# Sharing four PSUM banks by an account of when they come free, and MLP projections in halves

### What does this kernel compute?

```python
def attn(q, k, v):                          # per sequence and head
    p = softmax(q @ k.T * HD ** -0.5)
    return p @ v
for layer in range(4):
    h = norm(x) * (1 + scale1) + shift1
    x = x + attn(h @ Wq, h @ Wk, h @ Wv) @ Wo + bo
    h = norm(x) * (1 + scale2) + shift2
    x = x + attn(h @ Wq2, ctx @ Wk2, ctx @ Wv2) @ Wo2 + bo2
    h = norm(x) * (1 + scale3) + shift3
    if layer == 2:
        a, gate = split(h @ W1 + b1)        # 128 -> 2 x 512
        x = x + (a * gelu(gate)) @ W2 + b2
    else:
        x = x + gelu(h @ W1 + b1) @ W2 + b2 # 128 -> 512 -> 128
```

### Which lines change?

`ring_places` no longer goes round the four banks. It keeps a rough clock and, for each bank, the time at which its last piece should have been read, from two tables of microseconds per kind of work (how long TensorE takes, how long until the reader is done). A piece takes the bank, or the two neighbouring banks, that come free first. The up projection of an MLP whose slot is narrow, and of every GLU, is cut in two halves in successive slots, and its down projection likewise by sequence of the pair. The gelus of a plain MLP all stand in the slot of the second half; those of a GLU go with their half. All up projections begin one slot sooner, in the slot of their norm's transposes. A plain MLP's half of two column blocks shares one bank, which counts as held until the gelus; the bank of a down projection in halves is held until the second half.

```diff
-START, END = -3, SLOTS + 7
+START, END = -3, SLOTS + 8
...
-def up_slot(i):
-    return attention_out_slot(i - PAIRS) + 3
+def up_slot(i, half=0):
+    at = attention_out_slot(i - PAIRS) + 2
+    return at + half if in_halves(i) else at
+
+
+def in_halves(i):
+    at = attention_out_slot(i - PAIRS) + 2
+    return GLU[layer_of(i)] or at in QUAD and is_narrow(QUAD[at][0])
+
+
+def gelu_slot(i, half):
+
+    return up_slot(i, half) if GLU[layer_of(i)] else up_slot(i, 1)
+
+
+def down_slot(i, b):
+    return up_slot(i, 1) + 1 + (b if in_halves(i) else 0)
...
 def norm_slot(i):
-    return up_slot(i) - 1 if is_mlp(i) else FIRST[i] - lead(i) - 1
+    return up_slot(i) if is_mlp(i) else FIRST[i] - lead(i) - 1
...
 def out_slot(i):
-    return up_slot(i) + 1 if is_mlp(i) else attention_out_slot(i)
...
+    return down_slot(i, NB - 1) if is_mlp(i) else attention_out_slot(i)
...
+LENGTH = {"mod": 1.2, "heads": 1.0, "heads8": 0.55, "turned": 0.3, "back8": 0.25, "ctx": 0.3, "ctx_norm": 0.3, "ctx_proj": 0.45,
+          "norm": 0.25, "qk": 0.87, "qk8": 0.87, "back": 0.45, "o8": 0.25, "v": 0.43, "v8": 0.45, "out": 1.8, "up": 0.9}
+TAKEN = {"mod": 1.5, "heads": 1.0, "heads8": 0.8, "turned": 1.2, "back8": 0.8, "ctx": 0.6, "ctx_norm": 0.8, "ctx_proj": 0.8,
+         "norm": 1.0, "qk": 1.6, "qk8": 1.3, "back": 0.9, "o8": 1.5, "v": 0.9, "v8": 1.5, "out": 1.5, "up": 2.5}
+WIDE_SCORES, NARROW_SCORES, NARROW_SLOT, HELD = 1.0, 0.6, 3.3, 1e9
...
 def ring_places():
...
-        nonlocal at
-        if at + banks > RING:
-            at = 0
-        places[key] = (at, [there[b] for b in range(at, at + banks)])
-        for b in range(at, at + banks):
-            there[b] = key
-        at = (at + banks) % RING
+        nonlocal now
+
+        at = min((range(r, r + banks) for r in range(RING + 1 - banks)), key=lambda some: max(free[r] for r in some))
+        places[key] = (at, [there[r] for r in at])
+        now = max([now] + [free[r] for r in at]) + LENGTH[key[0]]
+        for r in at:
+            there[r], free[r] = key, now + TAKEN[key[0]]
...
-        for i in outs_at(n) + down_at(n):
+        for i in outs_at(n):
             place(("out", i))
-        for i in up_at(n):
-            for u in range(F // up_group(i)):
-                place(("up", i, u))
+        for i, b in downs_at(n):
+            if b == 0:
+                place(("out", i))
+                hold(("out", i))
+            else:
+                now += LENGTH["out"] / NB
+                hold(("out", i), now + TAKEN["out"])
+        for i, half in ups_at(n):
+            for u in range(F // 2 if i in GLU_MLP else 1):
+                place(("up", i, half, u))
+            if i in PLAIN_MLP and half == 0:
+                hold(("up", i, 0, 0))
+            elif i in PLAIN_MLP:
+                hold(("up", i, 0, 0), now + TAKEN["up"])
+        if n in NARROW_NO:
+            now = max(now, began + NARROW_SLOT)
```

More of the change, by code:

```diff
@@ L98, in attention_out_slot @@
     return FIRST[i] + (QUADS + 1 if is_wide(i) else QUADS + 2)
-def up_slot(i):
-    return attention_out_slot(i - PAIRS) + 3
+def up_slot(i, half=0):
[8 more added lines that the diff above has]
+    return up_slot(i, 1) + 1 + (b if in_halves(i) else 0)
 def norm_slot(i):
-    return up_slot(i) - 1 if is_mlp(i) else FIRST[i] - lead(i) - 1
+    return up_slot(i) if is_mlp(i) else FIRST[i] - lead(i) - 1
 def out_slot(i):
-    return up_slot(i) + 1 if is_mlp(i) else attention_out_slot(i)
-def up_group(i):
-    return 1 if GLU[layer_of(i)] else 2
+    return down_slot(i, NB - 1) if is_mlp(i) else attention_out_slot(i)
 def norms_at(n):
@@ L139, in back8_at, with ups_at, gelus_at, downs_at @@
     return [i for i in NARROW_ITEMS if out_slot(i) == n]
-def up_at(n):
-    return [i for i in MLP_ITEMS if up_slot(i) == n]
-def down_at(n):
+def ups_at(n):
+    return [(i, half) for i in MLP_ITEMS for half in range(2) if up_slot(i, half) == n]
+def gelus_at(n):
+    return [(i, half) for i in MLP_ITEMS for half in range(2) if gelu_slot(i, half) == n]
+def downs_at(n):
+    return [(i, b) for i in MLP_ITEMS for b in range(NB) if down_slot(i, b) == n]
+def mlp_outs_at(n):
     return [i for i in MLP_ITEMS if out_slot(i) == n]
@@ L151, in outs_at @@
     return [i for i in ATT_ITEMS if out_slot(i) == n]
-OUT_ORDER = [i for n in range(START, END) for i in outs_at(n) + down_at(n)]
+OUT_ORDER = [i for n in range(START, END) for i in outs_at(n) + mlp_outs_at(n)]
 OUT_NO = numbered(OUT_ORDER)
@@ L169, with hold @@
 SCORE, RING_AT, RING = 0, 4, 4
+LENGTH = {"mod": 1.2, "heads": 1.0, "heads8": 0.55, "turned": 0.3, "back8": 0.25, "ctx": 0.3, "ctx_norm": 0.3, "ctx_proj": 0.45,
[3 more added lines that the diff above has]
+WIDE_SCORES, NARROW_SCORES, NARROW_SLOT, HELD = 1.0, 0.6, 3.3, 1e9
 def ring_places():
-    at, there, places = 0, [None] * RING, {}
+    there, free, places, now = [None] * RING, [0.0] * RING, {}, 0.0
     def place(key, banks=1):
-        nonlocal at
-        if at + banks > RING:
-            at = 0
-        places[key] = (at, [there[b] for b in range(at, at + banks)])
-        for b in range(at, at + banks):
-            there[b] = key
-        at = (at + banks) % RING
+        nonlocal now
[4 more added lines that the diff above has]
+            there[r], free[r] = key, now + TAKEN[key[0]]
+    def hold(key, until=HELD):
+        for r in places[key][0]:
+            free[r] = until
     place(("mod", 0))
     for n in range(START, END):
+        began = now
         if n - 2 in WIDE_NO:
@@ L191, in ring_places @@
             place(("heads8", n - 2))
+        if n in QUAD:
+            now += WIDE_SCORES if n in WIDE_NO else NARROW_SCORES
         if n - 1 in QUAD:
@@ L345, in ring, with ring_pair @@
         def ring(key):
-            return ps[:, RING_AT + PLACE[key][0], :]
+            return ps[:, RING_AT + PLACE[key][0][0], :]
+        def ring_pair(key):
+            at = RING_AT + PLACE[key][0][0]
+            return ps[:, at:at + 2, :]
         small_loaded = sem("small_loaded")
@@ L438, in taken @@
                 if i in GLU_MLP:
-                    return glu_ready, F * GLU_MLP[i] + key[2] + 1
-                return hidden_ready, F * PLAIN_MLP[i] + up_group(i) * (key[2] + 1)
+                    return glu_ready, F * GLU_MLP[i] + F // 2 * key[2] + key[3] + 1
+                return hidden_ready, F * PLAIN_MLP[i] + F // 2 * (key[2] + 1)
             if kind == "ctx":
@@ L606, in _ @@
                     normalize_ctx(CTX_SCALE_AT[n])
-                for i in outs_at(n) + down_at(n):
+                for i in outs_at(n) + mlp_outs_at(n):
                     if i + PAIRS < ITEMS:
@@ L653, in take_back, with gelu @@
                                ).then_inc(oT_ready, 1)
-            def gelu(i):
+            def gelu(i, half):
                 e, layer = MLP_ITEM[i], layer_of(i)
-                for f in range(F):
-                    act.wait_ge(up_projected, F * e + (f // up_group(i) + 1) * up_group(i))
+                for u in range(F // 2):
+                    f = F // 2 * half + u
+                    act.wait_ge(up_projected, F * e + (f + 1 if GLU[layer] else F // 2 * (half + 1)))
                     if f == 0 and e >= 2:
@@ L664, in gelu @@
                     bias = small_part("h_b")[:, at:at + 1]
-                    g = up_group(i)
                     if GLU[layer]:
-                        nc.scalar.activation(gate[e % 2][:, f, :], ring(("up", i, f))[:, W:2 * W], GELU[layer],
+                        nc.scalar.activation(gate[e % 2][:, f, :], ring(("up", i, half, u))[:, W:2 * W], GELU[layer],
                                              bias=bias).then_inc(gate_ready, 1)
                     else:
-                        nc.scalar.activation(hidden[e % 2][:, f, :], ring(("up", i, f // g))[:, f % g * W:(f % g + 1) * W], GELU[layer],
+                        nc.scalar.activation(hidden[e % 2][:, f, :], ring(("up", i, half, 0))[:, u * W:(u + 1) * W],
+                                             GELU[layer],
                                              bias=bias).then_inc(hidden_ready, 1)
@@ L756, in _ @@
                     take_v(i, part)
-                for i in up_at(n):
-                    gelu(i)
+                for i, half in gelus_at(n):
+                    gelu(i, half)
         @block.vector
@@ L827, in divide @@
             def divide(n):
-                k, at = WIDE_NO[n], RING_AT + PLACE["heads", n][0]
-                o = ps[:, at:at + 2, 0:4 * (HALF + 1)].rearrange("p b (h d) -> p b h d", d=HALF + 1)
+                k = WIDE_NO[n]
+                o = ring_pair(("heads", n))[:, :, 0:4 * (HALF + 1)].rearrange("p b (h d) -> p b h d", d=HALF + 1)
                 dve.wait_ge(heads_ready, QUAD_NO[n] + 1)
@@ L873, in take_v8, with glu @@
                                         bias.unsqueeze(1).to_broadcast([P, NB, H, 8]), ALU.add).then_inc(v8_ready, 1)
-            def glu(i):
+            def glu(i, half):
                 e, k, layer = MLP_ITEM[i], GLU_MLP[i], layer_of(i)
```

(42 more changed lines are left out.)

### What did one profiled run look like?

The page is one execution under the profiler, slowest core; times in us unless marked ns, Lnnn a source line. Parts: engine busy times, 40 slices in busy tenths (PEclk is TensorE's granted clock), DMA queues, the critical chain, the costliest instruction groups (busy, mean ns, idle before and its releaser), DMA issues.

```text
span 796.5 us, 23985 instructions
## 1 busy us (share of the span) xinstructions
PE 722.5 (91%) x10024; PEld 590.4 (74%) x10024; DVE 505.5 (63%) x884; ACT 420.5 (53%) x828; POOL 342.4 (43%) x565
## 2 busy tenths in 40 slices
PE   5998988899989899899999999999999989888875
PEld 4776666687778778787878888888888877666664
DVE  4699887675765765656535445546445568889761
ACT  2455666556444444546465454445456457455663
POOL 5245335988877877856502201101102314523311
PEclk9999999999999999999999999999999999999999
DMA  8320000000000020000002000000000000000000
GB/s 323 150 105 5 3 2 2 2 2 2 2 1 3 2 107 2 2 2 2 3 9 99 2 2 2 2 2 2 2 2 1 2 2 2 2 2 2 9 8 14
DMA packets 5673, 17.70 MB, mean 22 GB/s; under 512 B 1472, under 2 KB 3776, under 8 KB 4800
## 3 DMA queue, kind: packets, MB, share of 16 engines
q1 hardware_dynamic: 5568, 16.18, 5.5%
HBM read 15.65 MB, written 0.52 MB: 20 GB/s over the span
## 4 chain that ended last, share of the span: by engine, by line
PE 76%; DVE 10%; ACT 5%; issue 4%; POOL 3%; DMA 0%; ACTq 0%; POOLq 0%; DVEq 0%
PE ps L988 9%; PE ps L1157 8%; PE ps L1100 8%; PE ps L1012 7%; PE ps L1136 7%; PE ps L1101 7%; PE ps L956 5%; PE ps L1036 5%; DVE top L814 4%; PE ps L974 4%; DVE shifted L823 4%; PE ps L965 4%; PE ps L1049 3%; PE ps L1000 2%; PE ps L1120 2%
## 5 line engine op out<-in xcount | busy, mean ns | idle before, releaser
L631 ACT ACTIVATE probsT<-ps 128x512 f32<-128x512 f32 x256 | 139.0, 594 | 270.2 <-PE ps L1012 270.1
L814 DVE TENSOR_REDUCE top<-ps 128x8 f32<-128x1024 f32 x128 | 156.6, 1224 | 45.0 <-PE ps L956 26.7
L823 DVE TENSOR_TENSOR shifted<-ps,top 128x1024 f32<-128x1024 f32 x128 | 156.7, 1224 | 4.4
L517 POOL TENSOR_TENSOR var_eps<-mean_var,epsilon 128x2 f32<-128x2 f32 x48 | 9.5, 199 | 268.8 <-DVE mean_var L773 268.8
L572 POOL TENSOR_TENSOR qk<-unrotated,small_sb 128x512 f32<-128x512 f32 x64 | 80.5, 1279 | 45.4 <-ACT unrotated L704 45.3
L988 PEld LDWEIGHTS ps<-v,probsT 128*64 128x64 f32 x2048 | 65.9, 137 | 38.1 <-DVE by_cos L860 16.0
L988 PE MATMUL ps<-v,probsT 128*64 128x65 f32 x2048 | 73.8, 224 | 20.1 <-DVE by_cos L860 10.1
L1012 PE MATMUL ps<-small_sb,shifted 64*128 64x64 f32 x2048 | 90.2, 228 | 0.6
L888 DVE TENSOR_TENSOR xs<-ps,xs 128x256 f32<-128x256 f32 x48 | 20.4, 424 | 104.7 <-PE ps L1157 86.6
L1012 PEld LDWEIGHTS ps<-small_sb,shifted 64*128 64x128 f32 x2048 | 76.1, 140 | 12.7 <-issue 1.6
L587 POOL TENSOR_SCALAR unrotated<-k,small_sb,zero 128x256 f32<-128x256 f32 x64 | 34.8, 561 | 107.9 <-ACT k L721 107.9
(11 more groups left out here) (108 smaller groups left out, 1317.7 us busy)
## 6 DMA issues: line engine op xcount, KB each, us to landing
wide_w<-weights_dram SPq DMA_DIRECT2D x4, 2048.0 KB, 8.2
w_sb<-weights_dram SPq DMA_DIRECT2D x3, 512.0 KB, 11.9
wide_w<-mod_w_dram SPq DMA_DIRECT2D x1, 1408.0 KB, 10.2
small_sb<-small_dram SPq DMA_DIRECT2D x1, 1233.5 KB, 7.2
w_sb<-weights_dram SPq DMA_DIRECT2D x4, 256.0 KB, 11.0
w_sb<-weights_dram SPq DMA_DIRECT2D x1, 768.0 KB, 13.4
xs<-x_dram SPq DMA_DIRECT2D x4, 128.0 KB, 3.1
out_dram<-xs SPq DMA_DIRECT2D x4, 128.0 KB, 1.8
```

What stands on the lines that cost most here:

```text
L631: nc.scalar.activation(probsT[k % 2][:, :, HALF * half:HALF * half + HALF], ring(("turned", n, half)).rearrange("p (j n) -> p j n", n=HALF ...
L814: nc.vector.tensor_reduce(top[k % 2][:].rearrange("p (h b) -> p h b", b=NB), score_blocks(), AX.X, ALU.max).then_inc(top_ready, 1)
L823: nc.vector.tensor_tensor(shifted[k % 2][:].rearrange("p (h b) m -> p h b m", b=NB), score_blocks(), top[k % 2][:].rearrange("p (h b) -> p ...
```

### How fast was the old version?

| | before |
|---|---|
| median of 3 runs | 801.52 us (799.15 to 801.85) |
| profiled execution: time, span | 798.32 us, 796.5 us |
| TensorE busy | 722.5 us (91%) |
| VectorE busy | 505.5 us (63%) |
| ScalarE busy | 420.5 us (53%) |
| GpSimd busy | 342.4 us (43%) |
| granted TensorE clock, mean | 0.998 |
| MLP up projections (L1036) | 160 matmuls, 39.1 us |
| MLP down projections (L1049) | 256 matmuls, 31.6 us |

### Faster or slower?

The kernel now needs 1.0% more time.

The change made the kernel slower: 808.37 us (median of 6 runs, 807.29 to 809.82) against 799.75 us for the kernel before on the same chip, a ratio of 1.0105 (95% interval 1.0085 to 1.0126). The profiled execution has a span of 806.6 us, 10.1 us more than before.

What follows compares the result with a forecast made beforehand. VectorE was taken to bound narrow layers and TensorE wide ones. Gains of 7 (plain MLPs), 2 (GLUs), 1.5 (tail) and 3.5 us (banks) made 14 us off 801.5, or 787.5; predicted 788 us, range 775 to 801.

Steps and rivals of the forecast that it cites:

- VectorE holds the narrow slots, and TensorE's gaps there swallow a half: Narrow layers: VectorE busy 17.92 of 20 us; some 0.9 us of projections per slot, swallowed in slots with gaps.
- 1.5 to 2 us back per plain MLP, four of them: 7 us: Narrow slots: projections of four plain MLPs, cut into halves over four slots, win 7 us; the Exp change stays on the path.
- Two gated MLPs in narrow slots, 2 us won; each adds a change of ScalarE's function: Narrow slots: two GLU items with twice the up work win 2 us by halves, despite an added function change each.
- The third MLP's gelus leave the tail's way: 1.5 us: Tail: the third MLP's gelus leave the slot before the last output projection, winning 1.5 us.
- The bank choice wins 3.5 us of the waits for the cosine product: Wide layers, TensorE the limit: another free bank pair wins 3.5 us of 10.1 us waiting for a q/k bank.
- The way to the other side: held banks and waits for the normalised input, 808 us: All 128 slots: wrong account and held banks add 0.1 us each, halves add input waits: 808 us; chance of slower 0.11.

Runs made afterwards that it cites:

- the account alone: New account of banks only, every MLP whole in its old slots with its norm a slot ahead, against the kernel before: 802.32 us, ratio 1.0021.

### Why was the prediction wrong?

The forecast was 788 us, 14 us off, and the time rose by 8.6 us, from 799.75 to 808.37 us. The main cause is the cutting of MLPs that also begin one slot sooner, and it acts through ScalarE's changes of function between gelu and Exp, each a load of 1.28 us. With every MLP whole and all else as in the change, the kernel took 797.10 us, 11.3 us less than the change (10.2 between the traces) and 0.5% less than before. With one function in place of gelu and Exp, the kernels with and without halves took 793.95 and 793.70 us: the cost of the halves is gone. It takes the sooner start as well: with halves, the same loads and every MLP one slot later, the kernel took 802.21 us, beside 802.32 us with these MLPs whole.

- **"VectorE holds the narrow slots, and TensorE's gaps there swallow a half."** Right of the slots without other work, wrong as a sum. The reasoning counted TensorE's time, and what ends an MLP's slots is ScalarE's queue. Take the plain MLP in slots 120 to 123. In slot 121 its first half is projected already, but its gelus wait for the second half, and then stand, with a load of 1.28 us on either side, ahead of slot 122's exponents, in the slot that also holds the output and q/k projections. Slot 122 takes 7.04 us, little less than the 7.50 of before, while the first half makes slot 120 longer by 1.57 us (4.90 against 3.33). The timeline of the changed kernel there (start, length, engine, line; L1092 is the up projection, L723 the gelus, L675 the copy of the heads, L1067 the scores' transposes, L684 the exponents):

```profile
749.38 1.13 PE L1092 MATMUL ps<-hT,w_sb 128*128 128x256 f32 x4
...
750.04 1.28 ACT L723 ACT_TABLE_LOAD   x1
...
751.34 1.57 ACT L723 ACTIVATE hidden<-ps,small_sb 128x256 f32<-128x256 f32 x4
...
752.78 0.39 ACT L675 COPY heads<-ps 128x256 f32<-128x256 f32 x1
...
753.18 1.28 ACT L684 ACT_TABLE_LOAD   x1
753.31 0.71 PE L1067 MATMUL ps<-small_sb,shifted 64*128 64x64 f32 x16 [1.57 <-ACT heads L675]
...
754.48 1.08 ACT L684 ACTIVATE probsT<-ps 128x512 f32<-128x512 f32 x2
```

  With the MLP whole and sooner, the gelus run a slot earlier and slot 122 takes 4.10 us (each line number is one less in that kernel):

```profile
737.73 1.28 ACT L722 ACT_TABLE_LOAD   x1
...
737.81 1.97 PE L1091 MATMUL ps<-hT,w_sb 128*128 128x256 f32 x8 [0.52 <-ACT hT L745]
...
739.02 1.63 ACT L722 ACTIVATE hidden<-ps,small_sb 128x256 f32<-128x256 f32 x4
```

  The halves thus take the sooner start away from ScalarE while TensorE still pays for it. Slots 120 to 123 were 18.79 us before, 19.45 after, 18.34 whole and sooner; with Exp alone they were 17.61 with halves and 17.92 whole.
- **"1.5 to 2 us back per plain MLP, four of them: 7 us."** This is the step of the sum that failed most: the slots of these four MLPs (24 to 31 and 120 to 126) lost 8.2 us in place of winning 7. In the trace of the change 2.5 us of the loss is a lower granted clock (the same work in slots 24 to 31 took 44.46 us in a trace at full clock there, 46.95 in this one); 5.7 us remain. What was taken for a saving is the time of TensorE's projections, while the load, the gelus, the load back and the exponents follow one another on ScalarE no sooner than before. The forecast had the change back to Exp on the path, at 1.02 us; it is a load of 1.28 us, of which its chain of waits shows 0.28 in another row. The size was nearer for another kernel: with the halves one slot later, so that the norm again stands a slot ahead, three of the four won 1.05 to 1.80 us and the fourth lost 2.24.
- **"Two gated MLPs in narrow slots, 2 us won; each adds a change of ScalarE's function."** The cost was named and given too little weight, and the two gated MLPs in wide slots were left out. All four together lost 7.5 us, of which 5.1 by the halves: whole, they took 110.14 us in place of 115.26, and before 107.79. In slot 87, a wide one with the first of them, the load was hidden while the whole up projection (3.62 us) ran over it; under half of it (1.89 us) it came out, and TensorE stood 1.40 us for a bank. With these four whole again the kernel took 801.53 us, 6.8 us less than the change, 2.5 of it the granted clock in slots 24 to 31.
- **"The third MLP's gelus leave the tail's way: 1.5 us."** The tail lost 4.5 us. This MLP is not cut, and its up projection, one slot sooner, stands ahead of the last heads in TensorE's queue; it waits 1.33 us for its input and then runs at half the granted clock (3.65 us against 1.89 us before). The tail is as long, 28.75 us, with every MLP whole, so the halves do not do this. With the account alone it was 26.60 us, so some 2.1 of the 4.5 us come with the account and the rest with the sooner start.

```profile
783.23 3.65 PE L1092 MATMUL ps<-hT,w_sb 128*128 128x256 f32 x8 [1.33 <-ACT hT L746]
...
786.81 0.64 PE L1055 MATMUL ps<-probsT,v 128*32 128x128 f32 x16
```

- **"The bank choice wins 3.5 us of the waits for the cosine product."** In the wide slots 37 to 54 it did (4.5 us in the change, 3.6 us alone), and the 10.1 us of waits are gone. As a whole kernel the account alone took 802.32 us, no gain: it gives the time back in narrow slots, around the MLPs and in the tail. What the forecast had not seen is that whole MLPs in wide slots win by the sooner start: slots 55 to 70 are 5.6 us shorter, and with the account alone they are 1.2 us longer than before.
- **"The way to the other side: held banks and waits for the normalised input, 808 us."** The time came out so, 808.37 us, by luck. Its own sum does not give it: 0.1 us in each of 128 slots is 12.8 us, or 814 us. Of the narrow slots without an MLP, 103 to 119 lost nothing and 0 to 23 lost 1.0 us in all. The wait for the input is 5.9 us, yet it is the same 5.9 us in the kernel without halves that took 797.10 us; and with held banks and halves but one function the loss is gone. One condition of this way did come true: the account is wrong where ScalarE runs late. TensorE's transposes stood 6.6 us for a bank that ScalarE had yet to empty, 1.57 us at each of three narrow plain MLPs and 1.36 at the fourth, against 0.4 us with every MLP whole.

Not tried: a gated MLP in halves with all its gelus in one slot, and the tail's MLPs alone put back by a slot. Why the granted clock fell in slots 24 to 31 in one trace of the same work and not in another is open.

The Trainium skill (ScalarE: Activation LUTs, "What ACT_TABLE_LOAD costs") gives about 1283 ns for a load, the same for every set, and the loads here average 1283 ns. It adds about 1380 ns of drain for each switch; the trace does not show that, as the load at 571.54 us begins 0.03 us after the copy before it ends, and the gelu follows 0.01 us after it.

### What carries over to other kernels?

Cutting a projection to fill one engine's gaps cuts the follow-up work too: look at the queue of the engine that reads it, above all where each visit there begins and ends with a change of function. A function load can be hidden under another engine's work in the same slot; here it was under 3.62 us of matmuls and came out under 1.89. A piece that is moved sooner on one engine gained here only where its reader moved with it. A move that helps in one kind of slot (the wide ones here, 5.6 us) is worth trying there alone, which no run here did. And before a difference in one part of a trace is put down to the edit, look at the granted clock there: 2.5 us of this change's 10.1 lay in slots where it alone differed from a kernel with the same work.

### What did the runs show of the hardware?

A change of ScalarE's function cost 1283 ns on average, with 31 loads as with 39. The granted clock is not fixed by the program alone: over the same matmuls its mean was 0.93 in one trace and 1.00 in another, 46.95 and 44.46 us. The mean granted clock of two kernels 10.2 us apart in span was the same, 0.987; the tail's last 26.6 us ran at a mean of 0.81 in the change.

```profile
780.00:806.60 26.60, 14.83 (x98) 11.21 (x94) 3.63 (x15) 8.23 (x18) 2.96 (x8) 0.81 0.06 15
```
